# A time-mix, attention and mixture-of-experts kernel: elementwise operands in PSUM, shifts folded into constants, doubled buffers, new instruction lists

**Profiler page.** One profiled execution on the slowest core, in us unless ns is written; L12 is line 12 of the kernel. 1 busy time (PEld: TensorE's weight loads), 2 busy tenths in 40 slices (PEclk: granted clock), 3 DMA queues, 4 the chain that ended last, 5 costly groups with the idle time before them and its releaser, 6 DMA issues.

```text
span 489.3 us, 5531 instructions
## 1 busy us (share of the span) xinstructions
PE 385.2 (79%) x1642; PEld 213.6 (44%) x1642; DVE 357.5 (73%) x680; ACT 316.2 (65%) x522; POOL 215.2 (44%) x214
## 2 busy tenths in 40 slices
PE   1560637596827899979998899899899999997891
PEld 1230314252414456446644554454564564454531
DVE  4499987979887897997969868882998772852200
ACT  2255575875664669876787769668737866837542
POOL 1145444505493248442942493456356162354201
PEclk9955557779576999988998999999999999999695
DMA  7300000000000000000000000000000000001101
GB/s 224 117 21 0 21 1 24 0 21 0 1 1 22 0 1 0 2 0 23 22 1 1 1 1 22 2 0 21 1 1 1 1 21 0 1 0 23 23 0 43
DMA packets 10349, 8.18 MB, mean 17 GB/s; under 512 B 832, under 2 KB 9808, under 8 KB 10192
## 3 DMA queue, kind: packets, MB, share of 16 engines
q1 hardware_dynamic: 10320, 7.83, 5.8%
HBM read 5.73 MB, written 2.10 MB: 16 GB/s over the span
## 4 chain that ended last, share of the span: by engine, by line
PE 44%; DVE 12%; ACT 6%; issue 5%; POOL 3%; POOLq 0%; DVEq 0%; ACTq 0%
PE p L1276 8%; PE p L1265 8%; PE p L1234 5%; PE p L1190 3%; PE p L1267 3%; DVE prod L970 3%; PE p L1196 2%; PE p L1118 2%; PE p L1215 2%; POOL prod L426 2%; ACT L484 2%; PE p L1137 2%; PE p L1242 2%; DVE xltok L826 1%; PE p L1207 1%
## 5 line engine op out<-in xcount | busy, mean ns | idle before, releaser
L484 ACT ACT_TABLE_LOAD x65 | 83.4, 1283 | 1.9 <-PEq L1475 0.7
L426 POOL TENSOR_TENSOR prod<-prod 128x512 f32<-128x512 f32 (+1 forms) x48 | 73.2, 1539 | 22.5 <-DVE prod L1009 20.9
L1265 PE MATMUL p<-h,w 128*128 128x512 f32 x192 | 65.7, 478 | 2.2 <-ACT unmask L667 0.9
L674 ACT ACTIVATE he<-p,vec 128x512 f32<-128x512 f32 x64 | 42.8, 685 | 37.1 <-PE p L1276 25.6
L1276 PE MATMUL p<-he,wt 128*128 128x512 f32 x128 | 63.4, 600 | 0.3 <-ACT he L674 0.3
L1009 DVE TENSOR_TENSOR prod<-p,kv 128x512 f32<-128x512 f32 x64 | 40.1, 682 | 7.1 <-PE p L1234 7.0
L970 DVE TENSOR_TENSOR prod<-p,kv 128x1024 f32<-128x1024 f32 x32 | 37.2, 1215 | 8.8 <-ACT kv L634 8.8
L1265 PEld LDWEIGHTS p<-h,w 128*128 128x128 f32 x192 | 38.1, 204 | 11.5 <-issue 5.4
L1118 PE MATMUL p<-cst,xltok 128*128 128x128 f32 x32 | 7.8, 390 | 42.3 <-DVE ztok L828 42.3
L1234 PE MATMUL p<-attn,spread 128*128 128x512 f32 x128 | 40.7, 452 | 0.0
L1196 PE MATMUL p<-kk,wt 128*128 128x512 f32 x64 | 32.4, 606 | 0.0
(11 more groups left out here) (198 smaller groups left out, 893.5 us busy)
## 6 DMA issues: line engine op xcount, KB each, us to landing
xtok<-x SPq DMA_DIRECT2D x16, 128.0 KB, 2.9
out<-otok SPq DMA_DIRECT2D x16, 128.0 KB, 2.5
prod<-setup_only SPq DMA_DIRECT2D x1, 1536.0 KB, 8.3
wt<-weights SPq DMA_DIRECT2D x1, 576.0 KB, 8.3
wt<-weights SPq DMA_DIRECT2D x1, 256.0 KB, 3.7
pen<-penalty_rows SPq DMA_DIRECT2D x1, 256.0 KB, 10.1
cst<-consts SPq DMA_DIRECT2D x1, 197.5 KB, 3.0
wt<-weights SPq DMA_DIRECT2D x1, 196.0 KB, 5.1
```

Source lines behind the costliest of these rows:

```text
L426: g.tensor_tensor(a, a, b, ALU.add).then_inc(s_add, 1)
L484: a.preload_act_table_set(functions)
L674: a.activation(he[:, e % 2, :], ps("pre", 8 * j + e)[:, :], ACT.Gelu, bias=V(f"be{e}")).then_inc(s_he, 1)
L1265: t.matmul(ps("pre", 8 * j + e)[:, :], w1[:, wp, e * C:e * C + C], h2[:, hp, :], start=(wp + hp == 0), stop=False)
```

**Timings so far.**

| | before |
|---|---|
| time, median of 3 runs | 491.72 us (489.06 to 492.24) |
| the profiled execution's own time | 491.11 us |
| its span | 489.3 us |
| TensorE matmul busy | 385.2 us (79%) |
| VectorE busy | 357.5 us (73%) |
| ScalarE busy | 316.2 us (65%), of it 83.4 us for 65 table loads |
| GpSimd busy | 215.2 us (44%) |
| granted TensorE clock, mean | 0.881 |

**Reference program.**

```python
x = x + attn_ref(norm(x), ...)         # L0_attn
x = x + ffn_ref(norm(x), ...)          # L0_ffn
# attn_ref
k, v, r = split(norm(x, g1, b1) @ W_tm);  each mixed with x of the step before
y = wkv(decay, first, k, v)            # recurrence, log-sum-exp state
x = x + sigmoid(r) * y
xn = norm(x, g2, b2)
kk = (xn @ W_cm) * cmk4 + xp4 * (1 - cmk4)
rr = sigmoid(xn * cmr + xp * (1 - cmr))
x = x + rr * (square(relu(kk)) @ W_cp)
# ffn_ref
q, k, v = split(x @ in_proj.T + b);  16 heads, softmax over the 8 rows
h = norm(x + ctx @ out_w.T + out_b, g3, b3)
assign = max index of the top 2 of softmax(h @ router.T + router_b)
out = the expert `assign` of  gelu(h @ w1[e].T + b1[e]) @ w2[e].T + b2[e]
return norm(h + out, g4, b4)
```

**Modification.** Steps are moved between engines, and between SBUF and PSUM:

- The second norm of the time mix (`ztok`) is made by ScalarE as scale times x plus shift; VectorE makes the small shift `m12`.
- Results of several steps are written back into the PSUM bank that they came from: the sum ahead of the rectifier, the tanh of the y steps, the gate of r, softmax's difference and exponential, the normed `xn`, the full rstd `r`. The next step then reads one operand from PSUM.
- The squared rectifier is split: ScalarE makes the rectifier, VectorE multiplies it with the value in PSUM.
- GpSimd loses the rstd parts, `cm_xn`, `cm_xlo` and `at_h`; VectorE makes the parts and the low half of `xg2`.
- The shifts b2 and b3 of two norms are no longer added to the activations. Their products with the weights are computed once at the start, by 15 small matmuls (one of them was there before), and added to constants (`hid_c`, `gate_c`, `be_c`, `rb_c`, and `b2c`).
- `x3`, `kv`, `prod`, `h2`, `maskt` and `unmask` have two buffers, `he` has three; `xl` is three buffers of a chunk in place of one of the whole length.
- Setup copies move from VectorE to ScalarE, and one setup semaphore becomes one for each piece.
- The lists of all engines and the bank table are written anew.

```diff
-        xg = sb("xg", [128, N])
...
-        xs = sb("xs", [128, B, TC])
...
-        x3 = sb("x3", [128, N])
-        kv = sb("kv", [128, 2, N])
-        prod = sb("prod", [128, B, N])
...
+        x3 = [sb(f"x3_{i}", [128, N]) for i in range(2)]
+        kv = [sb(f"kv_{i}", [128, 2, N]) for i in range(2)]
+        prods = [sb(f"prod_{i}", [128, B, N]) for i in range(2)]
...
-        h2 = sb("h2", [128, 2, N], F32R)
+        h2 = [sb(f"h2_{i}", [128, 2, N], F32R) for i in range(2)]
...
-        maskt = sb("maskt", [128, N], F32R)
-        unmask = sb("unmask", [128, N], BF16)
...
-        he = sb("he", [128, 2, N])
+        maskt = [sb(f"maskt_{i}", [128, N], F32R) for i in range(2)]
+        unmask = [sb(f"unmask_{i}", [128, N], BF16) for i in range(2)]
...
+        he = sb("he", [128, 3, N])
...
-            def ln_parts(j, st):
-
-                pool.wait_ge(s_re[st], j + 1)
-                g.tensor_tensor(r_parts[st], r[st], r_hi[st], ALU.subtract).then_inc(s_parts[st], 1)
...
-            def cm_xn(j):
-                pool.wait_ge(s_nrm["c"], j + 1)
-                after(pool, s_tr, j)
-                after(pool, s_xlo, j)
-                g.tensor_scalar(xg[:, :], xn[:, :], V("g2"), V("b2"), ALU.mult, ALU.add).then_inc(s_xn, 1)
-
-            def cm_xlo(j):
-                pool.wait_ge(s_xhi, j + 1)
-                pool.wait_ge(s_xn, j + 1)
-                g.tensor_tensor(xg2[:, 1, :], xg[:, :], xg2[:, 0, :], ALU.subtract).then_inc(s_xlo, 1)
...
-            def at_h(j):
-                pool.wait_ge(s_nrm["h"], j + 1)
-                after(pool, s_lgps, j)
-                after(pool, s_hlo, j)
-                g.tensor_scalar(h[:, :], y4[:, :], V("g3"), V("b3"), ALU.mult, ALU.add).then_inc(s_h, 1)
...
+            def tm_z(n):
+                act.wait_ge(s_m12, n + 1)
+                after(act, s_zT, n)
+                for i in range(TILES):
+                    ins = a.activation(ztok[:, i, :], xtok[:, i, :], ACT.Identity, scale=r12[:, i:i + 1], bias=m12[:, i:i + 1])
+                ins.then_inc(s_z, 1)
...
+                a.activation(v3(ps("k", n)[:, :]), dl[:, :, :], ACT.Tanh, scale=0.5, bias=half_u[:, 0:1]).then_inc(s_th, 1)
...
-                a.activation(rr[:, :, :], rr[:, :, :], ACT.Tanh, scale=0.5).then_inc(s_thr, 1)
+                a.activation(ps("r", n)[:, :], ps("r", n)[:, :], ACT.Tanh, scale=0.5).then_inc(s_thr, 1)
...
-                    a.copy(xn[:, :], ln_src(j, st)[:, :]).then_inc(s_kept[st], 1)
...
+                    a.activation(xn[:, :], ln_src(j, st)[:, :], ACT.Identity, scale=V("g2")).then_inc(s_kept[st], 1)
...
-                a.activation(r[st], log_v[st], ACT.Exp, scale=-0.5)
+                a.activation(ps(variance[st], j)[:, 128:256], log_v[st], ACT.Exp, scale=-0.5)
...
-                a.activation(xg2[:, 0, :], xn[:, :], ACT.Identity, scale=V("g2"), bias=V("b2")).then_inc(s_xhi, 1)
+                a.copy(xg2[:, 0, :], ps("cv", j)[:, :]).then_inc(s_xhi, 1)
...
+            def cm_relu(j, f):
+                act.wait_ge(s_kkm, 4 * j + f + 1)
+                after(act, s_kk2, 4 * j + f - 1)
+                a.activation(kk[:, f % 2, :], ps("hid", 4 * j + f)[:, :], ACT.Relu).then_inc(s_rl, 1)
...
-                a.activation(kv[:, i - 1, :] if i else src, src, ACT.Identity,
+                a.activation(kv[j % 2][:, i - 1, :] if i else src, src, ACT.Identity,
...
-                a.activation(pr[:, :, :, :], pr[:, :, :, :], ACT.Exp, scale=ATT_SCALE).then_inc(s_pr, 1)
+                a.activation(ps("sT", j)[:, :], ps("sT", j)[:, :], ACT.Exp, scale=ATT_SCALE).then_inc(s_pr, 1)
...
-                a.activation(h2[:, 0, :], y4[:, :], ACT.Identity, scale=V("g3"), bias=V("b3")).then_inc(s_hhi, 1)
...
+                a.copy(h2[j % 2][:, 0, :], h[:, :]).then_inc(s_hhi, 1)
...
-                after(act, s_moe, 8 * j + e - 1)
-                a.activation(he[:, e % 2, :], ps("pre", 8 * j + e)[:, :], ACT.Gelu, bias=V(f"be{e}")).then_inc(s_he, 1)
+                after(act, s_moe, 8 * j + e - 2)
+                a.activation(he[:, (8 * j + e) % 3, :], ps("pre", 8 * j + e)[:, :], ACT.Gelu, bias=be_c[:, e:e + 1]).then_inc(s_he, 1)
...
+                v.tensor_copy(bo_c[:, :], fold[:, 0:1])
+                v.tensor_tensor(be_c[:, :], vec[:, VI["be0"]:VI["be0"] + E], fold[:, 8:8 + E], ALU.add)
+                v.tensor_tensor(rb_c[:, :], cst[:, K_RB:K_RB + E], fold[:, 16:16 + E], ALU.add).then_inc(s_fold, 1)
...
                 for i in range(TILES):
-                    v.tensor_scalar(xltok[:, i, :], xtok[:, i, :], mv[:, i, 0:1], r1[:, i:i + 1],
-                                    ALU.subtract, ALU.mult)
-                    ins = v.tensor_scalar(ztok[:, i, :], xtok[:, i, :], mv[:, i, 0:1], r12[:, i:i + 1],
+                    ins = v.tensor_scalar(xltok[:, i, :], xtok[:, i, :], mv[:, i, 0:1], r1[:, i:i + 1],
                                           ALU.subtract, ALU.mult)
                 ins.then_inc(s_norm, 1)
...
+            def tm_m12(n):
+                dve.wait_ge(s_r12, n + 1)
+                v.scalar_tensor_tensor(m12[:, :], mv[:, :, 0], -1.0, r12[:, :], ALU.mult, ALU.mult).then_inc(s_m12, 1)
...
-                v.scalar_tensor_tensor(df[:, :, :], dl[:, :, :], 1.0, df[:, :, :],
+                v.scalar_tensor_tensor(df[:, :, :], v3(ps("k", n)[:, :]), 1.0, df[:, :, :],
                                        ALU.add, ALU.mult).then_inc(s_ysteps, 1)
...
-                v.scalar_tensor_tensor(df[:, :, :], rr[:, :, :], 1.0, df[:, :, :],
+                v.scalar_tensor_tensor(v3(ps("r", n)[:, :]), v3(ps("r", n)[:, :]), 1.0, df[:, :, :],
                                        ALU.add, ALU.mult).then_inc(s_ysteps, 1)
...
-                v.scalar_tensor_tensor(x2[:, :, cols_tm(1, n)], df[:, :, :], 0.25, xl[:, :, cols_tm(1, n)],
+                v.scalar_tensor_tensor(x2[:, :, cols_tm(1, n)], v3(ps("r", n)[:, :]), 0.25, xl[n % 3][:, :, 1:TC + 1],
                                        ALU.mult, ALU.add).then_inc(s_x2, 1)
...
+            def ln_parts(j, st):
+                dve.wait_ge(s_re[st], j + 1)
+                v.tensor_tensor(r_parts[st], ps(scales[st], j)[:, 128:256], r_hi[st], ALU.subtract).then_inc(s_parts[st], 1)
+
             def cm_scale(j):
-                ln_scale("c", xn, j)
+                dve.wait_ge(s_kept["c"], j + 1)
+                dve.wait_ge(s_rstd["c"], j + 1)
+                v.tensor_tensor(ps("cv", j)[:, :], xn[:, :], ps("cv", j)[:, :], ALU.mult).then_inc(s_nrm["c"], 1)
...
+            def cm_xlo(j):
+                dve.wait_ge(s_xhi, j + 1)
+                v.tensor_tensor(xg2[:, 1, :], ps("cv", j)[:, :], xg2[:, 0, :], ALU.subtract).then_inc(s_xlo, 1)
...
-                v.scalar_tensor_tensor(xpr[:, :, :], v3(xg[:, :]), V("cmr"), xpr[:, :, :],
+                v.scalar_tensor_tensor(xpr[:, :, :], v3(ps("cv", j)[:, :]), V("cmr"), xpr[:, :, :],
                                        ALU.mult, ALU.add).then_inc(s_tr, 1)
...
-                v.tensor_tensor(v3(kk[:, f % 2, :]), v3(ps("hid", 4 * j + f)[:, :]), xpk[:, :, :], ALU.add).then_inc(s_kkm, 1)
...
+                v.scalar_tensor_tensor(v3(ps("hid", 4 * j + f)[:, :]), v3(ps("hid", 4 * j + f)[:, :]), hid_c[:, f:f + 1], xpk[:, :, :],
+                                       ALU.add, ALU.add).then_inc(s_kkm, 1)
...
             def cm_relu2(j, f):
-                dve.wait_ge(s_kkm, 4 * j + f + 1)
...
-                v.scalar_tensor_tensor(kk2[:, f, :], kk[:, f % 2, :], 0.0, kk[:, f % 2, :],
-                                       ALU.max, ALU.mult).then_inc(s_kk2, 1)
+                v.tensor_tensor(kk2[:, f, :], ps("hid", 4 * j + f)[:, :], kk[:, f % 2, :], ALU.mult).then_inc(s_kk2, 1)
...
-                v.scalar_tensor_tensor(xpr[:, :, :], xpr[:, :, :], 1.0, v3(ps("mlp", j)[:, :]),
+                v.scalar_tensor_tensor(v3(ps("mlp", j)[:, :]), xpr[:, :, :], 1.0, v3(ps("mlp", j)[:, :]),
                                        ALU.add, ALU.mult).then_inc(s_o1, 1)
...
-                after(dve, s_add, 6 * j)
-                after(dve, s_ops, j)
+                after(dve, s_add, 6 * j - 6)
+                after(dve, s_ops, j - 1)
...
+                v.tensor_tensor(prods[(j + 1) % 2][:, 2 * i:2 * i + 2, :].rearrange("p s (b t) -> p s b t", b=B), q, k,
                                 ALU.mult).then_inc(s_prod, 1)
...
-                v.tensor_tensor(pr[:, :, :, :], S, smax[:, :, :].unsqueeze(2).broadcast_to([128, TILES, B, H]),
+                v.tensor_tensor(S, S, smax[:, :, :].unsqueeze(2).broadcast_to([128, TILES, B, H]),
                                 ALU.subtract).then_inc(s_sm, 1)
...
-                v.tensor_tensor(pr[:, :, :, :], pr[:, :, :, :],
+                after(dve, s_aT, j)
...
+                v.tensor_tensor(pr[:, :, :, :], S,
                                 sinv[:, :, :].unsqueeze(2).broadcast_to([128, TILES, B, H]),
                                 ALU.mult).then_inc(s_a, 1)
...
```

(104 more changed lines are left out.)

728 lines of the change are left out of this document (374 added, 354 removed).

**Outcome.** The kernel now needs 6.9% less time.

| | before | after |
|---|---|---|
| time, median of 4 runs each | 490.88 us (489.06 to 492.24) | 457.01 us (454.25 to 460.25) |
| span of the profiled execution | 489.3 us | 453.6 us |
| TensorE busy | 385.2 us | 382.5 us (84%) |
| VectorE busy | 357.5 us | 336.3 us (74%) |
| ScalarE busy | 316.2 us, 65 table loads | 326.9 us (72%), 53 table loads |

The change makes the kernel faster: the ratio after to before is 0.9312, 95% interval 0.9274 to 0.9350. That is 33.9 us by the medians, where 15 to 16 were predicted.

The account below looks back on a forecast made before the run. TensorE was taken as the limit from about 180 us on and as starved before, with VectorE busy there. From 491.7 us, 11 for VectorE's net relief in the head and 5 for buffers gave 475.7, say 476 us, range 461 to 491.

Parts of the forecast that it names:

- a little: At the kernel's end, where TensorE idles: the change can gain a little there, no size given.
- z on ScalarE: Norm's z half goes from VectorE to ScalarE: 15.5 us in all, about 11.6 us of it in the head.
- The squared rectifier: VectorE's rectifier instruction, 826 ns from SBUF: 0.14 us less on each of 32 with one operand in PSUM.
- y, gate and residual steps: Some twenty VectorE steps: 0.14 us less each; with the rectifier about 5 us in the head.
- Low half and rstd parts on VectorE: VectorE takes over the low half, 0.7 us a chunk, and small rstd parts: some 5 us against, in the head.
- A freer GpSimd: GpSimd with less work should disturb VectorE less; norm instructions of one shape mean 659 and 485 ns; no gain sized.
- Order and buffers: Double attention buffers and a third GELU buffer: 5 us of idle TensorE filled.
- The rival: ScalarE gains over 30 us, PSUM banks are held longer, GELU comes late, TensorE stalls: 502 us; slower given 0.12.

**Why the prediction was right in direction and too small.**

The kernel went from 490.9 to 457.0 us; 476 was predicted, range 461 to 491, so the forecast was 19 us short and its range didn't reach. That it would be faster, and mainly by filling TensorE's idle time at the start, came true; the sum that gave the number was wrong in most of its terms.

**The main cause.** The gain of 33.9 us comes from two parts together: the new order of the lists with the double buffers that it needs, and the moved steps. The order is worth less than half of the gain without the steps, and in the one way tried the steps gained nothing without the order. Four kernels, in us:

| | steps as before | steps moved |
|---|---|---|
| old order, single buffers | 490.9 | 524.5 |
| new order, more buffers | 476.2 | 457.0 |

With the new order and the old way of making z, rectifier, rstd parts and low half, the kernel took 476.2 us: 14.7 gained. The moved steps bring 19.2 more there. In the old order, with nearly all of the old buffers, the moved steps cost 33.6 us (for the places and banks chosen for them in that run). The columns are not quite pure: the second row has the y, softmax and residual steps out of PSUM in both kernels and the first in none, and the folded shifts are missing only in the kernel of 490.9 us. The forecast summed parts as if each were worth the same whatever the others do.

**Where it acts.** It was said that TensorE limits the kernel from about 180 us on and is starved before, and that its work stays as it is. This held in the main: it has 28 matmuls more, and is busy 2.7 us less at a higher granted clock (mean 0.924 against 0.881). TensorE was busy 125.3 us of the first 180 in place of 103.4, 21.9 of the 35.7 us by which the span shrank. But 6.4 us came out of the end, where it had been given "a little": TensorE idles 9.8 us behind 420 us in place of 16.2. The early stages run ahead of where they ran: the last z of the time mix starts at 218.5 us and not at 270.2.

**z on ScalarE, forecast 11.6 us: the step that failed most.** With z, the second half of the time mix's norm, alone put back on VectorE the kernel took 457.5 us, 0.5 more, which is within the spread of the runs. The forecast took VectorE's busy time in the head (33.6 of 40 us, 50.7 of 60) for the limit and priced the move at the time it frees. The waits told more: in the first 180 us of the kernel before, TensorE stood 41.6 us at the norm's transposes, once 15 us, for eight instructions that last 2.7 us at their medians. Of the 12.3 us stand before 149.8 us, 2.1 went by until ScalarE had made the rstd, 2.6 with other steps ahead in VectorE's list, and 7.3 with the eight instructions, which were stretched by 4.6. With the new lists and buffers, and the whole norm still on VectorE, the waits for its two halves come to 14.6 us. So the engine that makes z was not what starved TensorE. The lists are the likeliest cause: the first half, which VectorE makes and signals in the same way in both kernels, was waited for 28.2 us in the old lists with the moved steps and 3.7 in the new ones. But no run changed the lists and nothing else. ScalarE, moreover, is a link of the same chain: it is as busy as VectorE between 40 and 80 us after the change (32.2 and 32.3 of 40), so work that moves from one to the other frees little.

**The squared rectifier, forecast 0.14 us an instance, 4.5 us over all 32 and less in the head.** The size of one was right: 826 ns before, 681 after. Not in the sum was that the addition ahead of it, which took up the folded shift, rose from 683 to 751 ns, 2.2 us over 32. The worth of the step was missed by more: with this alone put back the kernel took 468.3 us, 11.3 more. The instruction means 901 ns there, 7.0 us more over 32; its own length and the earlier places of seven squares, which two SBUF slots force and a sum held in its PSUM bank doesn't, were not parted. The y, gate and residual steps, given the same 0.14 us on some twenty, fell by about 3 us over the eight chunks: the gate from 789 to 699 ns, the residual from 870 to 688, the mix of r from 817 to 738, the second y step from 809 to 787, the others by less than 10 ns.

**Low half and rstd parts on VectorE, forecast as 5 us against.** With them back on GpSimd the kernel took 459.9 us, so moving them gained some 3 to 4. VectorE is 9.4 us busier with them over the whole kernel (336.3 against 326.9), and it didn't matter; the low half itself takes 681 ns there, and 1399 on GpSimd in that run. A freer GpSimd was to disturb VectorE less, and the norm's first half did fall from 659 to 413 ns. But it means 418 with these steps back on GpSimd (busy 196.5 us), and 588 in the old lists with GpSimd busy only 172.5: so how much GpSimd does in all doesn't set it, and what stands beside the norm in time fits better.

**Order and buffers, forecast 5 us.** The forecast gave 5 us to the buffers and nothing to the new lists. Together, with the y, softmax and residual steps out of PSUM and the folded shifts, they are worth 14.7 with the old steps. This term was the least looked at, and the moved steps lost time without it.

**Not seen: table loads.** The new order groups ScalarE's functions so that 53 loads suffice in place of 65. Twelve put back, at places chosen for that run, cost 7.5 us. The Trainium skill (ScalarE: Activation LUTs, What ACT_TABLE_LOAD costs) gives about 1283 ns for a load; the trace agrees, 1283 ns, and shows ScalarE busy 15.4 us more for the twelve. The page counts a drain of about 1380 ns with every switch, 2.66 us together. The trace of the kernel before differs: each load but the first starts within 0.03 us of the end of ScalarE's instruction ahead of it, and in 61 of 65 cases the next instruction starts 0.02 us or less behind the load, so a switch costs 1.28 us there and not 2.66.

**The rival, 502 us with ScalarE overloaded.** It didn't come about in the changed kernel: ScalarE's load grew by 10.7 us and not by over 30, 15.4 us of table loads having gone. A relative of it showed in the old order: with the moved steps there VectorE waited 17.2 us for ScalarE's rectifier, and the kernel took 524.5 us. That is a late hand-over between engines; GELU coming late, which the rival named, hardly shows: TensorE's waits for it before the second expert matmuls are 0.1 us in all there.

**What stays open.** Put back one at a time, z, rectifier and GpSimd's parts cost 0.5, 11.3 and 2.9 us, 14.7 together, and all at once 19.2; the 4.5 between is interaction or the spread of the runs, and no run resolves it. The buffers weren't tried alone. The y, softmax and residual steps out of PSUM and the folded shifts weren't tried alone either; they are in the 14.7 us of order and buffers.

**What to carry to other kernels.**

Where engines follow fixed lists, look first for the wait that is long against the step waited for: 15 us for eight instructions of 2.7 us points at what stands ahead of them, and here moving half of them to another engine changed the time by 0.5 us. A step moved between engines wants new lists: price step and order together, since the same moves were worth 19 us in one order and cost 34 in another. A result left in its PSUM bank can do more than shorten the next instruction: where SBUF has fewer slots for it than PSUM has banks, it also lets that instruction come later. Count ScalarE's table loads in old and new lists when steps change places.

**What the hardware showed that was not expected.**

VectorE's instructions with all operands in SBUF have the usual duration at the median and a long tail. The squared rectifier out of SBUF (128x512, float32) took 691 ns at the median and 2161 at most before the change, and 683 and 2882 with only this step put back as it was; with one operand in PSUM it took 682 and 692. The norm's first half, 128x128 out of SBUF, took 344 ns at the median and 2370 at most before, 341 and 1373 after.

The two engines' timelines of the kernel before, side by side in one norm (start us, us; these VectorE instructions take 0.34 us at the median):

```profile
145.91 1.17 POOL L379 TENSOR_TENSOR bvx<-bvx,vv 128x512 f32<-128x512 f32 x1
147.07 0.83 POOL L400 TENSOR_SCALAR xg<-xn,vec 128x512 f32<-128x512 f32 x1
148.04 1.29 POOL L405 TENSOR_TENSOR xg<-xg 128x512 fp32r<-128x512 f32 x1
```

```profile
145.95 1.21 DVE L826 TENSOR_SCALAR xltok<-xtok,mv,r 128x128 f32<-128x128 f32 x1
...
147.34 0.64 DVE L826 TENSOR_SCALAR xltok<-xtok,mv,r 128x128 f32<-128x128 f32 x1
...
148.14 1.28 DVE L826 TENSOR_SCALAR xltok<-xtok,mv,r 128x128 f32<-128x128 f32 x1
```

Each of the three ends 0.08 to 0.09 us after the GpSimd instruction beside it. So do all 18 of the norm's 64 instructions there that took over 0.4 us: each has a GpSimd instruction that ends 0.07 to 0.09 us before it, and lies beside GpSimd's work for at least eight tenths of its time. That GpSimd's work stretches them was still not isolated by a run. The Trainium skill (SBUF — State Buffer, SBUF: two separate sides) says that a VectorE instruction with two SBUF inputs and a GpSimd instruction that reads SBUF need the same pair of ports, and that the one that starts first holds it until its end while the other is blocked. The trace agrees as far as it goes: the squared rectifier with two SBUF inputs is stretched, and the form with one input in PSUM isn't. The norm's instructions read one tensor and two columns of scalars, so for them the trace shows the ends that fall together, and not which ports are shared.
